# A graph network layer pair: Dn and the mean of gamma and W2 by row products instead of TensorE products, with the orders of four engines laid out anew and 7 warm-up matmuls

### Which function is being tuned?

```python
h = jnp.maximum(_layernorm(x), 0.0)
# L0: hypergraph convolution, relu, layer norm, hypergraph convolution
H = (adj != 0).astype(x.dtype)
w = adj.reshape(N, -1)[:, :C]                      # the first row of adj
xw = jnp.einsum('ncd,hd->nch', h, W1)              # 256 -> 512
Dn = jnp.einsum('nce,ne->nc', H, w)
Dn = jnp.where(Dn > 0, 1.0 / Dn, 0.0)
Be = H.sum(axis=1)
Be = jnp.where(Be > 0, 1.0 / Be, 0.0)
m = Be[:, :, None] * jnp.einsum('nce,nch->neh', H, xw)
z = Dn[:, :, None] * jnp.einsum('nce,neh->nch', H, m) + b1
r = layer_norm(relu(z), gamma, beta)
y = hypergraph_conv(r, adj, W2, b2) + h            # 512 -> 256, same H, Dn, Be
x = x + y
# L1: attention over adj, three powers of the transition matrix times Wk
...
```

### What was edited?

Dn becomes a product of each row of H with the first row of adj and a sum along the row: two tiles of the first graph are multiplied by GpSimd and summed by ScalarE, the other six by one VectorE instruction each. The first row of adj must then stand in every partition: for the first graph TensorE transposes its columns, and for the second a DMA spreads it. The mean of gamma and W2 is made by VectorE from W2 with its rows in partitions, in two instructions, and two transposes turn it into a row. ScalarE scales W2 by gamma, and GpSimd subtracts the mean. Scaling h for the skip moves from GpSimd to ScalarE, the small columns are loaded from ScalarE's queue, and w2_n is loaded ahead of w2 and the second graph. The warm-up is 7 matmuls instead of 14, followed by twelve transposes for the rows of adj, b1 and gamma. TensorE's list is written out by instruction groups; apart from the products named it has nearly the same order of stages, with waits moved into the groups. The lists of the other engines are ordered anew.

```diff
-WARM_MATMULS = 14
+WARM_MATMULS = 7
...
-        adj_f, r_f, e_f = wide, wide, wide
+        adj_f, terms_w, r_f, e_f = wide, wide, wide, wide
...
-        B1_BANK = MEAN_BANK = 2
-        DN_BANK = (3, 2)
+        W_ROW_BANK, B1_BANK, MEAN_BANK = 2, 3, 3
+        GAM_ROW_BANK = 1
...
-            sp.dma_start(cols_c[:, :], cols).then_inc(ld_cols, 16)
             sp.dma_start(flat(w1_f), w1_t).then_inc(ld_w1, 16)
+            sp.dma_start(w2_n[:, :, :], w2.rearrange("(c p) n -> p c n", p=P)).then_inc(ld_w2n, 16)
             sp.dma_start(flat(w2_f), w2_t).then_inc(ld_w2, 16)
             for h in range(2):
                 load_x(1, h)
             for t in range(TI):
                 load_adj(1, t)
+            sp.dma_start(w_row[1][:, :], adj[1, 0:1].broadcast_to([P, C])).then_inc(ld_wr, 16)
             for h in range(2):
                 load_adjt(1, h)
             sp.dma_start(rest_row[:, :], rows(rest, REST)).then_inc(ld_rest, 16)
...
-            def h_of(t):
-
-                pool.wait_ge(h_lo_made, done(0, t))
-                pool.tensor_scalar(h_f[0][:, t, :], h_f[0][:, t, :], rs_x[:, 0, 0, t:t + 1], None,
-                                   ALU.mult).then_inc(h_made[0], 1)
-
-            def gamma_mean():
-
-                pool.wait_ge(ld_cols, 16)
-                pool.tensor_scalar(gam_mean[:, :], gam_c, 1.0 / HID, 0.0, ALU.mult, ALU.add).then_inc(made_gam, 1)
-
-            def w_lo():
-
-                pool.wait_ge(w_hi_made, 1)
-                pool.tensor_tensor(w_pair[:, :, 1], w_c, f32(w_pair[:, :, 0]), ALU.subtract).then_inc(w_lo_made, 1)
+                                   ALU.subtract).then_inc(h_lo_made[b], 1)
+
+            def dn_product_of(t):
+
+                pool.wait_ge(made_w_row, 1)
+                pool.wait_ge(inc_made, t + 1)
+                pool.tensor_tensor(terms_w[0][:, t, :], f32(inc[0][:, t, :]), w_row[0][:, :],
+                                   ALU.mult).then_inc(dn_product_made, 1)
+
+            def centre_w2(c):
+
+                pool.wait_ge(made_w2g, c + 1)
+                pool.wait_ge(made_mean_row, 1)
+                pool.tensor_tensor(w2_f[:, c, :], w2_f[:, c, :], mean_row[:, :], ALU.subtract).then_inc(made_w2c, 1)
...
             pool.wait_ge(made_half, 1)
+
+            v_of(0, 0, 0, 2)
             rs_of(0, 0, 0, 2)
+            dn_product_of(0)
+            v_of(0, 0, 2, 4)
             rs_of(0, 0, 2, 4)
-            gamma_mean()
-            w_lo()
-            for t in range(TI):
-                h_of(t)
-            for d in range(TD):
-                w1_lo_of(d)
+            w1_lo_of(0)
+            dn_product_of(1)
+            w1_lo_of(1)
+            xh_of(0, 0)
+            v_of(0, 1, 0, 4)
             rs_of(0, 1, 0, 4)
-            for t in range(TI):
+            for t in range(3):
+                centre_w2(t)
+            for t in range(3):
                 h_lo_of(1, t)
-            for c in range(TH):
-                w2_lo_of(c)
-            rs_of_r(0)
-            for t in range(TI):
+            centre_w2(3)
+            h_lo_of(1, 3)
+            for t in range(TI):
+                w2_lo_of(t)
+            for t in range(1, TI):
                 xh_of(0, t)
-            for t in range(TI):
-                skip_of(0, t)
+            v_r_of(0)
+            rs_r_of(0)
...
+            act.dma_start(cols_c[:, :], cols).then_inc(ld_cols, 16)
...
-            def w_hi():
-
-                act.wait_ge(ld_cols, 16)
-                act.activation(w_pair[:, :, 0], w_c, ACT.Copy).then_inc(w_hi_made, 1)
-
             def w1_hi_of(d):
 
                 act.wait_ge(ld_w1, 16)
                 act.activation(w1_hi[:, d, :], w1_f[:, d, :], ACT.Copy).then_inc(w1_hi_made, 1)
 
+            def w_row_of():
+
+                act.wait_ge(pe_row_of, 1)
+                act.activation(w_row[0][:, :], ps[1][:, W_ROW_BANK, :], ACT.Copy).then_inc(made_w_row, 1)
+
+            def dn_sum_of(t):
+
+                act.wait_ge(dn_product_made, t + 1)
+                act.activation(terms_w[0][:, t, :], terms_w[0][:, t, :], ACT.Copy,
+                               accum_out=dn_t[:, 0, 0, t:t + 1]).then_inc(dn_pool_made, 1)
+
+            def h_of(t):
+
+                act.wait_ge(h_lo_made[0], t + 1)
+                act.activation(h_f[0][:, t, :], h_f[0][:, t, :], ACT.Copy,
+                               scale=rs_x[:, 0, 0, t:t + 1]).then_inc(h_made[0], 1)
+
+            def scale_w2(c):
+
+                act.wait_ge(ld_cols, 16)
+                act.wait_ge(ld_w2, 16)
+                act.activation(w2_f[:, c, :], w2_f[:, c, :], ACT.Copy, scale=gam_c[:, c:c + 1]).then_inc(made_w2g, 1)
+
+            def mean_row_of():
+
+                act.wait_ge(pe_gam, 1)
+                act.activation(mean_row[:, :], ps[1][:, MEAN_BANK, 0:D], ACT.Copy).then_inc(made_mean_row, 1)
+
             def b1_of():
 
-                act.wait_ge(pe_b1, 1)
+                act.wait_ge(pe_row_of, 2)
                 act.activation(b1_row[:, :], ps[1][:, B1_BANK, :], ACT.Copy).then_inc(made_b1, 1)
+
+            def gam_row_of():
+
+                act.wait_ge(pe_row_of, 3)
+                act.activation(gam_row[:, :], ps[1][:, GAM_ROW_BANK, :], ACT.Copy).then_inc(made_gam_row, 1)
...
             act.wait_ge(made_ones, 4)
+
+            w_row_of()
             h_hi_first_of(0)
             h_hi_first_of(1)
-            flip_of(0)
+            gam_row_of()
+            dn_sum_of(0)
+            h_of(0)
             h_hi_first_of(2)
             h_hi_first_of(3)
+            flip_of(0)
+            b1_of()
+            h_of(1)
             flip_of(1)
-            w_hi()
             flip_of(2)
+            w1_hi_of(0)
             flip_of(3)
-            w1_hi_of(0)
             for t in range(TI):
                 m_hi_of(0, t)
+            h_of(2)
+            dn_sum_of(1)
             w1_hi_of(1)
-            b1_of()
-            for d in range(TD):
-                u_hi_of(0, d)
-            norm(0, 1, 0, h_f, TI - 1)
-            for t in range(TI):
-                if t < TI - 1:
-                    norm(0, 1, t + 1, h_f, TI - 1)
-                h_hi_of(1, t)
+            u_hi_of(0, 0)
+            for t in range(3):
+                scale_w2(t)
+            u_hi_of(0, 1)
+            mean_row_of()
+            h_of(3)
+            scale_w2(3)
+            norm(0, 1, 0, h_f, 3)
+            norm(0, 1, 1, h_f, 3)
+            h_hi_of(1, 0)
+            h_hi_of(1, 1)
+            norm(0, 1, 2, h_f, 3)
+            norm(0, 1, 3, h_f, 3)
+            h_hi_of(1, 2)
             relu_of(0, 0)
+            relu_of(0, 1)
+            h_hi_of(1, 3)
...
-            def dn_of(b):
-
-                pe.wait_ge(w_lo_made, 1)
-                for t in range(TI):
-                    for e in range(TI):
-                        last = mm(ps[1][:, DN_BANK[b], 2 * t:2 * t + 2], inct[b][:, e, col(t)],
-                                  w_pair[:, TI * b + e, :], e == 0, e == TI - 1)
-                last.then_inc(pe_dn, 1)
...
+            def row_of_columns(bank, columns):
+
                 for c in range(TH):
-                    last = pe.transpose(ps[1][:, B1_BANK, col(c)], b1_c[:, c:c + 1].broadcast_to([P, P]), ident[:, :])
-                last.then_inc(pe_b1, 1)
-
-            def mean_of_gamma():
-
-                pe.wait_ge(ld_w2, 16)
-                pe.wait_ge(made_gam, 1)
-                pe.wait_ge(made_b1, 1)
-                for c in range(TH):
-                    last = mm(ps[1][:, MEAN_BANK, 0:D], gam_mean[:, c:c + 1].broadcast_to([P, P]), w2_f[:, c, :],
-                              c == 0, c == TH - 1)
+                    last = pe.transpose(ps[1][:, bank, col(c)], columns[:, c:c + 1].broadcast_to([P, P]), ident[:, :])
+                last.then_inc(pe_row_of, 1)
+
+            def mean_of_columns():
+
+                pe.wait_ge(made_mean, TD)
+                for d in range(TD):
+                    last = pe.transpose(ps[1][:, MEAN_BANK, col(d)], mean_c[:, d:d + 1].broadcast_to([P, P]),
+                                        ident[:, :])
                 last.then_inc(pe_gam, 1)
...
             pe.wait_ge(made_ident, 2)
             for _ in range(WARM_MATMULS):
-                mm(ps[1][:, 3, 0:P], ident[:, :], ident[:, :], True, True)
+                mm(ps[0][:, 3, 0:P], ident[:, :], ident[:, :], True, True)
+            pe.wait_ge(ld_cols, 16)
+            row_of_columns(W_ROW_BANK, w_c)
+            row_of_columns(B1_BANK, b1_c)
+            row_of_columns(GAM_ROW_BANK, gam_c)
             pe.wait_ge(made_ones, 4)
-            for i in range(TI - 1):
-                flip(i)
-                m_part(0, i)
-            flip(TI - 1)
+
+            for t in range(3):
+                flip(t)
+                m_hi_mm(0, t)
+                m_lo_mm(0, t)
+            flip(3)
             m_last(0)
-            b1_of_columns()
-            u_of(0)
-            dn_of(0)
-            mean_of_gamma()
-            z_first_of(0, 2)
-            for t in range(2, TI):
```

(333 more changed lines are left out.)

592 lines of the change are left out of this document (286 added, 306 removed).

### What does the profiler show before the change?

One profiled execution on the slowest core, in us unless ns is written; L12 is line 12 of the kernel. 1 busy time (PEld: TensorE's weight loads), 2 busy tenths in 40 slices (PEclk: granted clock), 3 DMA queues, 4 the chain that ended last, 5 costly groups with the idle time before them and its releaser, 6 DMA issues.

```text
span 119.6 us, 2336 instructions; the slowest of 8 cores (118.5 to 119.6 us)
## 1 busy us (share of the span) xinstructions
PE 113.1 (95%) x802; PEld 105.3 (88%) x802; DVE 91.0 (76%) x257; ACT 60.6 (51%) x126; POOL 58.2 (49%) x85
## 2 busy tenths in 40 slices
PE   4969999999999999999999999999999999999990
PEld 4959779889999699889999999988898899999980
DVE  0649437899399992799998479998996999398662
ACT  4056753199528140468604685897946964150000
POOL 2305990459309970468955994043530003995000
PEclk9999999999999999999999999999999999999999
DMA  3899999889930000000000000000000000002222
GB/s 100 182 282 305 325 332 341 212 190 311 330 131 1 5 0 0 0 0 5 0 0 3 5 0 0 0 0 0 5 0 0 0 0 0 5 0 80 98 88 88
DMA packets 5371, 10.24 MB, mean 86 GB/s; under 512 B 624, under 2 KB 1904, under 8 KB 5232
## 3 DMA queue, kind: packets, MB, share of 16 engines
q1 hardware_dynamic: 5360, 10.10, 27.9%
HBM read 9.05 MB, written 1.05 MB: 84 GB/s over the span
## 4 chain that ended last, share of the span: by engine, by line
PE 75%; DVE 11%; DMA 5%; issue 3%; ACT 2%; POOL 2%; SPq 1%; POOLq 0%; DVEq 0%
PE ps L633 69%; DMA xs<-in_x 5%; PE ps L732 3%; DVE st_x L978 2%; DVE wide L1120 2%; DVE xs L1093 1%; POOL rs_x L295 1%; PE ps L654 1%; DVE hy_lo L1112 1%; PE ps L785 1%; DVE terms_s L1180 1%; DVE inc L1124 1%; DVE inct L1129 1%; DVE r L1098 1%; PE ps L823 1%
## 5 line engine op out<-in xcount | busy, mean ns | idle before, releaser
L633 PE MATMUL ps<-hy_lo,inc 128*128 128x256 f32 x96 | 22.6, 281 | 1.2 <-DVE hy_lo L1013 1.2
L633 PE MATMUL ps<-hy_hi,inc 128*128 128x258 f32 (+1 forms) x96 | 23.6, 292 | 0.0
L633 PE MATMUL ps<-w_hi,r 128*128 128x256 f32 (+1 forms) x96 | 19.4, 320 | 0.0
L633 PEld LDWEIGHTS ps<-hy_lo,inc 128*128 128x128 f32 x96 | 16.8, 189 | 1.4 <-DVE hy_lo L1013 1.4
L633 PE MATMUL ps<-r,inct 128*128 128x256 f32 x96 | 17.3, 281 | 0.0
L633 PEld LDWEIGHTS ps<-hy_hi,inc 128*128 128x128 f32 x96 | 16.9, 189 | 0.2
L633 PE MATMUL ps<-wk_hi,r 128*128 128x258 f32 (+1 forms) x64 | 16.8, 341 | 0.2 <-DVE r L1098 0.2
L633 PEld LDWEIGHTS ps<-w_hi,r 128*128 128x128 f32 x96 | 14.1, 188 | 1.3
L633 PEld LDWEIGHTS ps<-r,inct 128*128 128x128 f32 x96 | 13.9, 188 | 0.1
L633 PEld LDWEIGHTS ps<-wk_hi,r 128*128 128x128 f32 x64 | 11.1, 188 | 1.7 <-DVE r L1098 0.4
L372 POOL TENSOR_TENSOR r<-y,r 128x256 fp32r<-128x256 f32 x8 | 5.9, 762 | 12.7 <-ACT r L533 12.7
(11 more groups left out here) (114 smaller groups left out, 257.3 us busy)
## 6 DMA issues: line engine op xcount, KB each, us to landing
wide<-in_adj SPq DMA_DIRECT2D x8, 256.0 KB, 7.6
adjt<-in_adj_t SPq DMA_DIRECT2D x4, 512.0 KB, 15.6
rest_row<-in_rest SPq DMA_DIRECT2D x1, 1152.5 KB, 16.1
xs<-in_x SPq DMA_DIRECT2D x4, 256.0 KB, 7.7
y<-in_w_t SPq DMA_DIRECT2D x2, 512.0 KB, 9.5
out_dram<-xs SPq DMA_DIRECT2D x8, 128.0 KB, 1.7
y<-in_wk SPq DMA_DIRECT2D x1, 768.0 KB, 18.5
w_n<-in_w SPq DMA_DIRECT2D x1, 512.0 KB, 17.0
```

The costliest lines, as they stand in the source:

```text
L633: return pe.matmul(dst, stationary, moving, start=first, stop=last, skip_group_check=True)
```

### How long did it take before?

| what | before |
|---|---|
| time, median of 3 runs | 122.1 us (121.81 to 122.28) |
| profiled execution: time, span of its slowest core | 121.42 us, 119.6 us |
| spans of the 8 cores | 118.5 to 119.6 us |
| granted TensorE clock, cores 0 to 7 | 0.995 to 1.000 |
| TensorE matmuls (PE) | 113.1 us busy (95%), 802 instructions |
| VectorE (DVE) | 91.0 us busy (76%), 257 instructions |
| ScalarE (ACT) | 60.6 us busy (51%), 126 instructions |
| GpSimd (POOL) | 58.2 us busy (49%), 85 instructions |
| all idle time of PE that the waits name | 3.5 us, of it 1.6 before its first instruction |

### Faster or slower?

The kernel now needs 4.4% less time.

| what | before | after |
|---|---|---|
| time, median (4 runs each, the same chip) | 121.95 us (121.46 to 122.28) | 116.44 us (116.14 to 116.98) |
| ratio after to before | | 0.9556 (95% interval 0.9507 to 0.9606) |
| span of the profiled execution | 119.6 us | 114.6 us |
| TensorE matmuls busy | 113.1 us, 802 instructions | 107.4 us, 758 instructions |
| VectorE busy | 91.0 us | 92.6 us |

The account below looks back on a forecast made before the run. The prediction took TensorE to bound the kernel where the change acts. From 122.1 us it subtracted 5.4 of removed work and added 0.9 for later u and 1.7 of new waits: 119.3 us, range 117.2 to 122.2.

Parts of the forecast that it names:

- What bounds the kernel: Whole kernel: TensorE bounds it, busy 113.1 of 119.6 us, with 88 matmuls for 16.18 us without a wait from 14.51 us.
- The work removed, 5.4 us: TensorE's unbroken stretch: Dn products of both graphs (1.84 us each) and mean (1.97 us) leave, a 0.22 us transpose returns.
- A later start of u, 0.9 us: First graph: ScalarE's added copies, scaling and sum before m_hi, about 0.60 us each, partly in gaps, delay u by 0.9 us.
- New waits of TensorE for VectorE's added row products, 1.7 us: Around second graph's h and second stage's u_lo and y_lo: VectorE's slack is short, so TensorE waits 1.7 us more.
- the case named as the strongest on the other side: VectorE's 8 us and GpSimd's centring reach TensorE nearly fully: 6.5 us waits for 5.4 saved, 123.2 us; slower given 0.14.
- GpSimd's centring ahead of its low parts of h: Second graph: GpSimd's centring stands before h_lo and, with VectorE's added work, delays TensorE; 6.5 us of waits together.
- The price of a row product, 0.96 to 1.10 us: VectorE: each of six Dn and two mean products over 512 columns costs this, like beta and W2; about 8 us.
- Fewer warm-up matmuls, nothing: Kernel start: seven warm-up matmuls are replaced by twelve transposes, and the start waits for x anyway; no effect.

### Why the prediction had the direction right and the size wrong

The main cause of the outcome: TensorE is a single unbroken stream, and the change took work out of it that costs 4.6 us. With the two-column products for Dn and the mean product run again at their old places in the changed kernel, results unused, its stretch of TensorE from the first low product to the last 192 matmuls grew from 77.1 to 81.7 us on the four cores at full clock; the kernel before has 82.1 us. The other 0.5 us are the net of everything else in the change, the new lists of the engines above all, with the later start of u already paid; the largest piece that the timelines show is u of the second graph, 3.7 us from start to start with the new lists and 4.3 us before. No time was given back for the row products. Time went from 121.95 to 116.44 us, where 119.3 us and a range from 117.2 us were predicted.

- **What bounds the kernel: right.** TensorE was busy 113.1 of 119.6 us, and after the change the list of its waits names none from 14.81 us on.
- **The work removed, 5.4 us: too large by 0.8 us or a little more.** The term added the busy times of the two groups of Dn products, 1.84 us each, and of the mean, 1.97 us, less 0.22 us for two transposes that come back. These busy times overlap the next group: in the kernel before, the Dn products start at 18.65 us, the mean at 20.35 us and z at 21.98 us, which is 1.70 and 1.63 us.

```profile
21.98 0.58 PE L633 MATMUL ps<-w_hi,r 128*128 128x512 f32 x1
```

  Measured as a whole the products cost 4.6 us, and the two transposes 0.14 us from start to start.
- **A later start of u, 0.9 us: 0.3 us.** u starts at 14.81 instead of 14.51 us. TensorE waits 0.9 us for ScalarE's m_hi there, where it waited 0.3 us, but b1's four transposes, which stood just ahead of u, now run with the warm-up, so most of the longer wait costs nothing. ScalarE is 5.4 us busier over the whole kernel, and little of that stands on the way to its first m_hi. In a later execution u came another 0.8 us later on two of eight cores, as ScalarE's high part of W1 stands ahead of m_hi and waited for its load; in the kernel before it stands ahead of m_hi too.
- **New waits of TensorE for VectorE's added row products, 1.7 us: none, and this is the step that failed.** Behind the start of u the list of waits of the changed kernel names none. About 0.7 us came back as small delays in z and y of the first graph and m of the second, against the same kernel with TensorE's products put back, but they are the same with the row products left out. The term came from VectorE's load, put at about 8 us, and from a slack that was judged short without being read out of the timeline. With all row products of the three engines left out of the changed kernel, the stretch was 77.0 us, as with them. Where they stand decides this: in the kernel with the old orders and without TensorE's products (118.74 us), ten such products, six of them right ahead of the shift of h of the second graph, made TensorE wait 4.1 us instead of 0.8 us, and the time rose by 5.05 us, to 123.79 us, the lower clock behind that pause included. So the case named as the strongest on the other side, added work whose cost reaches TensorE, is real for another placement, but not for this one. Of GpSimd's centring ahead of its low parts of h, the other half of that case, little is left: m of the second graph takes 0.3 us longer than in the changed kernel with TensorE's products put back, and its first low products start right behind GpSimd's first low part.
- **The price of a row product, 0.96 to 1.10 us: 0.68 us.** The rows taken as like, 0.96 and 1.10 us for the product of beta and W2 at 41.47 and 42.47 us, ran beside additions on GpSimd:

```profile
40.43 3.73 POOL L340 TENSOR_TENSOR xs<-xs,rest_row 128x256 f32<-128x256 f32 x4
```

  In the changed kernel GpSimd's timeline shows nothing from 36 to 43 us, and the same instruction takes 0.68 us. All four kernels with old orders that were run show the same pair beside the same additions, 0.94 to 0.96 us and 1.10 to 1.11 us; none of them changed GpSimd's work alone. The Trainium skill, "SBUF — State Buffer", section "Who interferes with whom", says that a VectorE instruction with two SBUF inputs contends with a GpSimd instruction that reads SBUF. The traces agree with that: 1.03 us on average beside the additions and 0.68 us without them.
- **The worth of the orders: not priced at all.** With the old orders and the products merely left out, the time was 118.74 us and the stretch 79.2 us, 2.1 us more than with the new orders. The old orders would have turned part of the freed time into a wait: m of the second graph hung on statistics that stood behind u_lo in VectorE's list, while VectorE idled 2.43 us ahead of u_lo. With these two statistics moved ahead of the first u_lo, and the second u_lo put behind the means, the stretch was 77.8 us. The forecast had no term for what orders gain; here they had to be laid out anew for the removal to count in full. Of the remaining 0.7 us, 0.6 us lie in the last 6 us of the stretch, behind TensorE's last transposes of x of the second graph; the orders of VectorE around its scores and first a, with ScalarE's abs and exp, were changed as in the new kernel and gave nothing, so the cause stays open.
- **Fewer warm-up matmuls, nothing: not contradicted.** TensorE waits for VectorE's first low part of h in both kernels, 1.2 us before and 1.4 us after, and the stretch of TensorE used here begins behind that wait. No run changed the number of warm-up matmuls alone.

### What carries over to other kernels?

Where one engine is an unbroken stream, take the price of removed work from start to start of its groups, and treat the same work on other engines as free only if the timeline shows idle time at the place in their lists. Then look one step further: removal makes the next producer late, so find what feeds the stage behind the gap and whether it stands in a list behind something that waits for a third engine; here two statistics moved ahead of such an instruction, and a second one of its kind put behind them, were worth 1.4 us. Take the duration of a VectorE instruction from rows in which GpSimd does the same as it will beside it.

### What did the runs show of the hardware?

- **A lower clock on one die for part of a kernel.** On the chip of the experiments the kernel before and the changed kernel with TensorE's products put back ran with mean clocks of about 0.975 on cores 4 to 7 in most of their runs. For the latter, cores 4 to 7 show granted clocks of 0.81 from 30 to 42 us, and core 0 shows 1.00 there. Core 4 (us, then busy time of TensorE, its weight loads, VectorE, ScalarE and GpSimd, the granted clock, DMA share, GB/s):

```profile
33.00:36.00 3.00, 3.00 (x25) 3.00 (x23) 2.57 (x13) 2.45 (x6) 2.02 (x3) 0.81 0.51 196
...
39.00:42.00 3.00, 3.00 (x23) 2.96 (x23) 3.00 (x11) 1.68 (x5) 0.27 (x1) 0.81 0.01 3
```

  From 46 us on these cores are at 1.00 again, with TensorE as busy as before. The spans were 120.8 to 121.7 us on cores 4 to 7 and 118.5 to 119.9 us on the others, and the stretch was 83.5 to 83.9 us against 81.7 us. The changed kernel and the four variants without the products in which TensorE had no long pause had 0.994 or more on all cores of that chip, so there the gain was 6.0 us (123.01 to 116.98 us). Why these kernels stayed at full clock isn't shown. The Trainium skill, "TensorE: Matmul & The Clock Gate", Part 1, tells of a peak-current limiter that takes a whole die to 13/16 of the clock when several of its cores run dense matmuls, and holds it there while the load lasts. The level agrees with the 0.81 here; the duration doesn't, as the clock came back to 1.00 with TensorE as busy as before.
- **A pause costs twice.** After 4.1 us without a matmul, TensorE ran at a granted clock of 0.50 (1.2 GHz) for 5.4 us. This was the kernel with the old orders and ten row products where they are used. The 24 products of m of the second graph took 5.48 us in it, and 3.36 us in the same kernel without the row products.
- **Two columns cost almost as much as 256.** The 16 two-column products took 1.70 us from start to start, 106 ns each. Products of 256 and 258 columns start 117 ns apart in the same kernel (m of the first graph, six steps from 12.82 to 13.52 us). Each two-column product has a weight load of 128 columns of its own, 192 ns long and overlapped with its neighbours.
